# Attention: GpSimd in VectorE's place for the product of raw sums and spread reciprocals

## The edit

The function `finish`, with its wait for the transfer into `rcb` and its multiplication, is taken out of VectorE's program and put into GpSimd's, at the same step number (`END_AT`), behind that step's bias. GpSimd's loop is lengthened to reach the last of them, and its memset of `b_o`, which stood behind the loop, moves into it. Nothing else changes.

```diff
+            def finish(h):
+                pool.wait_ge(rcb_in, (h + 1) * 16)
+                pool.tensor_tensor(rcb[:], raw[h % 2][:], rcb[:], ALU.mult).then_inc(ot_done, 1)
+
-            for x in range(NX + NR):
+            for x in range(NX + NR + END_AT + 1):
                 ...
                 if x < NX:
                     gated(x)
-                if x >= NR and x % NR == NG:
+                if NR <= x < NX + NR and x % NR == NG:
                     split_neg(x // NR - 1)
-            pool.wait_ge(weighed, (NH - 2) * AV_N + NEAR_N)
-            pool.memset(b_o, 0.0).then_inc(bias_zero, 1)
+                if x == FIRST_LOADS:
+                    pool.wait_ge(weighed, (NH - 2) * AV_N + NEAR_N)
+                    pool.memset(b_o, 0.0).then_inc(bias_zero, 1)
+                if due(x, END_AT) is not None:
+                    finish(due(x, END_AT))
...
-            def finish(h):
-                dve.wait_ge(rcb_in, (h + 1) * 16)
-                dve.tensor_tensor(rcb[:], raw[h % 2][:], rcb[:], ALU.mult).then_inc(ot_done, 1)
-
             for x in range(NX + NR + END_AT + 1):
                 ...
-                if due(x, END_AT) is not None:
-                    finish(due(x, END_AT))
```

## What the kernel has to compute

```python
q, k, v = (split_heads(hidden_states @ W.T + b) for W, b in ((Wq, bq), (Wk, bk), (Wv, bv)))  # (8, 16, 1024, 16)
gates = sigmoid(proj.reshape(B, H, N, 2, 4).sum(-1))
gate_out = gates[..., 0:1] * (gates[..., 1:2] * gru_const - 1.0) + 2.0
gated_bias = gate_out * pos_bias[None]              # relative position bias, times a gate per query
scores = einsum('bhid,bhjd->bhij', q, k) / sqrt(D) + gated_bias
attn = softmax(scores, axis=-1)
out = einsum('bhij,bhjd->bhid', attn, v)            # numerator / row sum: the division is what the change moves
x = layernorm(x + out @ Wo.T + bo)
x = layernorm(x + moe_ffn(x))                       # top 2 of 8 experts, with capacity and fallback
```

## Baseline

| | |
|---|---|
| median of 3 runs | 3567.72 us (3561.06 to 3575.47) |
| the profiled execution: own time, span | 3563.47 us, 3561.7 us |
| attention, roughly | 360 to 2165 us of the span |
| busy in the span: PE, DVE, ACT, POOL | 90%, 60%, 59%, 36% |
| the product of `raw` and `rcb` on VectorE | 64 times, 691 / 860 / 976 ns (min / median / max) |

### Its profile

How to read it: one execution, slowest core, us unless ns; L and a number is a source line. 1 busy time by engine, 2 the same in 40 slices (tenths; PEclk the granted TensorE clock), 3 DMA queues, 4 the chain that set the end, 5 groups by cost and what they waited for, 6 DMA issues and landing times. The chain is left out here.

```text
span 3561.7 us, 61662 instructions
## 1 busy us (share of the span) xinstructions
PE 3195.0 (90%) x20712; PEld 2081.1 (58%) x20712; DVE 2138.8 (60%) x5230; ACT 2096.5 (59%) x4107; POOL 1287.5 (36%) x1772
## 2 busy tenths in 40 slices
PE   7968999999999999999999996653799999999992
PEld 5544454444444445454444545642688888888882
DVE  6869888888888888888888874554011111111115
ACT  4548888888888889888888881110232233233221
POOL 3444444444434344443444430354222222222221
PEclk9989999999999999999999998775899999999996
DMA  7882323333232333232323224432566666666666
GB/s 241 272 277 57 81 70 76 66 90 70 74 77 66 79 75 77 66 77 74 81 63 81 64 59 141 137 116 73 180 213 199 202 215 203 200 213 204 199 204 211
DMA packets 286782, 465.08 MB, mean 131 GB/s; under 512 B 58482, under 2 KB 195316, under 8 KB 267794
## 3 DMA queue, kind: packets, MB, share of 16 engines
q1 hardware_dynamic: 250002, 409.69, 38.6%
q0 software_dynamic: 25728, 34.82, 4.6%
q10 hardware_dynamic: 10752, 16.78, 1.3%
HBM read 316.25 MB, written 144.45 MB: 129 GB/s over the span
## 5 line engine op out<-in xcount | busy, mean ns | idle before, releaser
L819 DVE CUSTOM_DVE_ANT_0 tot<-sc,gbias 128x1024 f32<-128x1024 f32 x1024 | 1239.5, 1210 | 24.6 <-POOL gbias L677 23.8
L677 POOL TENSOR_SCALAR gbias<-slab_a,gs 128x484 f32<-128x484 f32 x1024 | 683.2, 669 | 966.9 <-DVE negm L819 949.6
L873 ACT ACTIVATE probs<-tot,negm 128x640 f32<-128x640 f32 (+2 forms) x1024 | 766.1, 748 | 75.9 <-DVE negm L819 73.3
L719 PE MATMUL sc<-ks,qs 120*128 120x512 bf16 x2048 | 621.9, 385 | 69.0 <-DVE negm L819 46.5
L1423 ACT ACTIVATE f_hid<-f_ph,f_w_up 128x256 f32<-128x256 f32 (+1 forms) x584 | 268.1, 459 | 676.7 <-PE f_ph L1382 671.7
L882 ACT ACTIVATE far_t<-fb 128x512 f32<-128x512 f32 x1013 | 574.3, 567 | 92.8 <-PE fb L759 83.1
L831 DVE COPY near_t<-pb 128x256 f32<-128x256 f32 (+1 forms) x1024 | 398.0, 389 | 217.0 <-PE pb L740 209.9
L1382 PE MATMUL f_ph<-f_xt,f_w_up 128*128 128x256 f32 (+1 forms) x2336 | 486.0, 366 | 9.0 <-DMA f_w_up<-in_w_up 8.1
L892 ACT ACTIVATE near_t<-pa 128x256 f32<-128x256 f32 (+1 forms) x1024 | 448.0, 437 | 73.0 <-PE pa L731 57.8
L1394 PE MATMUL f_py<-f_w_down,f_hid 128*128 128x256 f32 x2176 | 481.6, 379 | 0.0
L731 PEld LDWEIGHTS pa<-ident,probs 128*128 128x128 f32 x2560 | 330.0, 141 | 241.4 <-issue 96.5
(11 more groups left out here) (184 smaller groups left out, 2862.5 us busy)
## 6 DMA issues: line engine op xcount, KB each, us to landing
f_w_down<-in_w_down SPq DMA_DIRECT2D x73, 1152.0 KB, 5.3
f_w_up<-in_w_up SPq DMA_DIRECT2D x73, 1028.0 KB, 7.9
xg_d<-fill SPq DMA_DIRECT2D x113, 260.0 KB, 2.9
ks<-k_d SPq DMA_DIRECT2D x192, 128.0 KB, 4.4
qs<-q_d SPq DMA_DIRECT2D x384, 64.0 KB
v_d<-vt SPq DMA_DIRECT2D x16, 1024.0 KB, 6.2
vs<-v_d SPq DMA_DIRECT2D x32, 512.0 KB, 4.5
rcb<-rc_d SPq DMA_DIRECT2D x64, 256.0 KB
```

The source lines that it names most:

```text
L677: pool.tensor_scalar(gbias[x % NG][:, SIDE:SIDE + BAND], slab[:, hh, :], gs[u % 2][:, i, hh:hh + 1], 1.0, ALU.mult, ALU.mult).then_inc(gbi ...
L719: mm = pe.matmul(sc[:, x % 2, c * 512:(c + 1) * 512], qs[u % 2][0:120, hh, i * P:(i + 1) * P], ks[u % 2][0:120, hh, c * 512:(c + 1) * 512] ...
L819: dve.tensor_tensor_reduce(tot[x % 2][:], sc[:, x % 2, :], gbias[x % NG][:, w:w + N], -1.0, 3.0e38, ALU.add, ALU.min, negm[h % 2][:, c:c + ...
L873: act.activation(probs[x % 2][:, 0:hi - lo], tot[x % 2][:, lo:hi], ACT.Exp, bias=negm[h % 2][:, c:c + 1], scale=-1.0).then_inc(near_done, 1)
```

## Forecast, written ahead of the run

The prediction took TensorE, closely followed by VectorE, to bound attention; 35 us for late transfers plus 3 us for the others, less a quarter absorbed, gave about +28 us: 3596 us, range 3566 to 3622 us.

## Measured

The kernel now needs 1.6% more time.

| | before | after |
|---|---|---|
| median of 8 runs | 3566.99 us (3561.06 to 3575.47) | 3626.51 us (3617.55 to 3633.35) |
| ratio, 95% interval | | 1.0163 (1.0149 to 1.0177), 59.5 us slower |
| the profiled execution: own time, span | 3563.47 us, 3561.7 us | 3637.0 us, 3635.2 us |
| the product of `raw` and `rcb`: min / median / max | 691 / 860 / 976 ns, VectorE | 1262 / 1277 / 1293 ns, GpSimd |
| waits for the transfer into `rcb` | 62.8 us in 27, VectorE | 336.5 us in 64, GpSimd |

Nearly all of the growth, 68 us, lies between the start of VectorE's first step of attention (264 us before, 266 us after) and that of its last.

A forecast was written before the change was run, and what follows sets the result against it.

The forecast's parts named there:

- TensorE is the fullest engine, and a stall of VectorE over a microsecond reaches it: In attention, VectorE closely follows TensorE in load; its stalls over about a microsecond reach TensorE, while slightly less work gives little.
- the 77 us of such waits: In attention, between 600 and 2200 us, the scores' waits for VectorE's step two before were said to sum to 77 us.
- After the transfer GpSimd multiplies 1.32 us, then makes the bias, and VectorE gets it 2.0 us after the landing: At GpSimd's step 40: product 1.32 us, bias 0.67 us; VectorE goes on 2.0 us after the transfer, against 0.69 us before.
- Each late transfer costs 1.3 us more: Half units where VectorE had waited for the transfer, 27 of 64, each lose 1.3 us: 35 us in all.
- In the others the cost is about 0 to +5 us: Half units without a late transfer: half lose 0.3 us, half gain little; about 0 to +5 us, entered as 3.
- A quarter is absorbed by the two score buffers: Between VectorE and TensorE in attention, the score buffers perhaps absorb a quarter of the 35 + 3 us of stalls.
- The strongest way to the other side: Most landings fit GpSimd's 2.0 us; half of VectorE's freed 55 us reaches TensorE: about 3545 us. Faster by over 0.5%: chance 0.07.

## Looking back

### Why the direction was right and the size half of what it was

**The main cause, shown.** GpSimd comes to step 40 two steps ahead of VectorE (in all of the first 60 half units), waits there for the spread reciprocals, multiplies for 1.28 us, and only then makes the next bias in 0.67 us, without which VectorE can't go on. VectorE so starts its next step 1.95 us after the landing, where before it did 0.61 us after a landing that it had waited for. Its waits for a bias rose from 23.8 to 154.3 us, and TensorE's idle time ahead of the scores from 69.0 to 127.3 us; the kernel became 59.5 us slower. With product and store three steps later and everything else as in the changed kernel, it took 3505.2 us, some 120 us less than the changed kernel and 60 us less than the kernel before, at an unchanged product of 1.28 us: it was the place in the order that cost, not the engine.

**The forecast against the sum of the profile.** The forecast was about +28 us: 35 us in the half units where VectorE had waited for the transfer, 3 us in the others, less 10 us absorbed by the score buffers. Over the first 60 half units of the profiled executions the same three terms are 30 us and 19 us of longer step 40, and 18 us on top where a reduction was put down: 67 us. The first term was near; the other two are the steps that failed.

**"TensorE is the fullest engine, and a stall of VectorE over a microsecond reaches it": right.** TensorE's waits for VectorE ahead of the scores grew by 58 us, of the 73.5 us between the profiled executions, and TensorE was busy another 20 us longer for the same matmuls. But the 77 us of such waits that the prediction read in the kernel before count stalls twice: it added the waits of the weight loads, 46.0 us, and of the matmuls, 30.7 us, and all 21 waits of matmuls fall together with a wait of the weight load ahead of them. The sum did not use this number.

**"After the transfer GpSimd multiplies 1.32 us, then makes the bias, and VectorE gets it 2.0 us after the landing": right**, measured 1.28 + 0.67 us. The 1.32 us came from a like form, with bf16 output, in another part of the kernel. The Trainium skill, GPSIMD Engine Reference, section Elementwise — side-by-side cycle accounting, has an addition of two tensors of 2048 elements take 1.96 times as long on GpSimd as on VectorE; the trace agrees roughly for the product of 512, 1277 against 691 ns, 1.85 times.

**"Each late transfer costs 1.3 us more": right for the step, too little for the half unit.** In the 23 half units that had waited before (of the first 60), VectorE's step 40 grew by 1.32 us on average, but the half unit by 1.75 us, 40 us in sum where 35 were put down.

**"In the others the cost is about 0 to +5 us": the step that failed first.** I had seen landings only where VectorE waited for them, and put down that half of the rest lose 0.3 us each and the other half gain little. The changed kernel, where GpSimd waits for all 64, shows them: 4.8 to 8.5 us from the issue, half of them over 5.7 us. Before, VectorE began its product in these 37 others 5.3 to 6.9 us after the issue, so by these landings none left the whole 1.95 us that GpSimd needs. The share was about right and the price was not: 15 of the 37 grew shorter, by 0.1 to 0.35 us, but the 22 others grew by 1.4 us on average. In all the 37 lost 0.50 us of step 40 on average and 27 us of time; 10 of these 27 came from two whose transfer now landed late as well.

**"A quarter is absorbed by the two score buffers": the step that failed in sign.** The half units grew by 67 us for 49 us of step 40. With steps over 2.4 us, a half unit's length follows the length of step 40 one for one: odd half units took 29.4 us at 2.44, 29.7 at 2.69, 30.6 at 3.63. Only the even ones have slack, and only below some 2.0 us (26.9 us from 1.72 to 2.06). Some half units cost more than their step 40: in one, after TensorE stood idle 4.75 us, its clock was granted at 0.53 for the next 3 us, near 1.2 GHz, and a pair of score matmuls took 1.03 instead of 0.60 us. Half units with such a stretch rose from 9 to 20 of the first 60. They alone cost more than the length of their step 40, by 0.6 to 3.0 us each, 13 us in sum before and 29 us after: 16 of the 18 us. The length of step 40 does not decide it by itself, as among those of 4.0 to 4.7 us some had a stretch of half clock and some had none. For the same matmuls TensorE was busy 3215 us instead of 3195. The Trainium skill, TensorE: Matmul & The Clock Gate, section HAM oscillation — how this bites in real kernels, describes the same pattern of a wait followed by matmuls at half clock; these rows agree.

**The strongest way to the other side**, that landings are early enough for GpSimd's 1.95 us to fit, so that the time falls to about 3545 us, did not happen at step 40. With product and store at step 43 it did: 3505 us.

**How much the wait alone did.** With GpSimd made to wait as well but VectorE multiplying as before, the kernel was 14 us slower than before; with GpSimd waiting and multiplying one column of 512, it was level with the kernel before (ratio 0.9999): VectorE then went on 0.87 us after most landings, against 0.61 us where it had waited itself and mostly 0.78 to 0.90 us where it had not. I had not foreseen the 14 us: I took a bias of 0.67 us made beside a product of 0.69 us to be free. The bias took 1.17 us there, and the longer step 40 that came of it, 11.5 us in sum over 60 half units, is all of the 11.3 us between the profiled executions.

### What to carry to other kernels

Be wary of giving an engine that runs ahead to feed another a wait that belongs to the slower one's time: what counted here was not whether the engine has free time (GpSimd was 36% busy) but what stands behind the wait in its order, and how long the stretch is from the landing to the next thing that others need. Try such work later by as many steps as the engine has work in hand; here GpSimd ran two steps ahead, with three buffers, and three steps, the only distance tried, turned 60 us of loss into 60 us of gain. Of that gain 51 us came as well with the product left on VectorE and moved by the same three steps, so it is the later place that pays, and a gain of GpSimd over VectorE is not settled. In these traces a transfer that nobody waits for has no known landing, so a price that depends on it needs the whole range.

### What the runs showed of the hardware

A two-input product of 128x512 f32 took 691 to 694 ns on VectorE where no bias of GpSimd's ran beside it, and longer where it started beside a bias under way: unless that bias had less than 0.15 us left, the product ended 0.53 to 0.54 us after it. That made 860 to 976 ns for most at step 40 and 1023 to 1051 ns at step 43. Where the product started first, as in the kernel where GpSimd waits for the same transfer and VectorE multiplies, it kept its 0.69 us and the bias took 1.17 us instead of 0.67 us. So whichever came second took longer, the product by up to 0.36 us in these two kernels, the bias by 0.50 us. The Trainium skill, GPSIMD Engine Reference, section Key points, names VectorE instructions with two SBUF inputs among those that contend with GpSimd, and these rows agree. VectorE's step, with one input in PSUM, took 1210 ns before and 1212 ns after, and GpSimd's product stayed between 1262 and 1293 ns in the kernel after: moved to GpSimd, the product slows nothing that the traces show. A bias under way when VectorE's product starts, in the timeline before and with the product at step 43:

```profile
1239.08 0.67 POOL L677 TENSOR_SCALAR gbias<-slab_a,gs 128x484 f32<-128x484 f32 x1 [1.09 <-DVE negm L819]
...
1239.42 0.86 DVE L847 TENSOR_TENSOR rcb<-raw,rcb 128x512 f32<-128x512 f32 x1
```

```profile
1216.52 0.67 POOL L678 TENSOR_SCALAR gbias<-slab_a,gs 128x484 f32<-128x484 f32 x1 [0.88 <-DVE negm L820]
1216.67 1.05 DVE L848 TENSOR_TENSOR rcb<-raw,rcb 128x512 f32<-128x512 f32 x1
```

One 256 KB transfer that spreads four rows over 128 partitions took 4.8 to 8.5 us from its issue to the start of the product that waited for it. In the long case shown, 8.5 us, loads of K and Q were issued behind it, and the DMA engines were taken up (share 1.08 from 738 to 741 us, 1.12 from 741 to 744 us, counted by the start of each packet); that the loads made it long was not tested.
